# Four transformer layers on one core: rows that carry the residual through the experts, moments and scales computed inside the expert stage, and projections that end before their last stores

### What is the reference?

```python
# x is (4 batches, 1024 tokens, 128 features), fp32
x = x + L0_attn(layernorm(x), ...)   # 16 heads of 8, causal
x = x + L0_ffn(layernorm(x), ...)    # 16 soft experts, 2 of them per token, and a shared one
x = x + L1_attn(layernorm(x), ...)   # 16 heads of 8
x = x + L1_ffn(layernorm(x), ...)    # mix of each token with the one ahead
x = x + L2_attn(layernorm(x), ...)   # 8 heads of 64, causal
x = x + L2_ffn(layernorm(x), ...)    # one of 8 experts per token, 512 rows per expert
x = x + L3_attn(layernorm(x), ...)   # two cosine maps per head
x = x + L3_ffn(layernorm(x), ...)    # one of 8 experts per token, 512 rows per expert

# both switch layers: a token is kept while its expert has fewer than 512 rows
h = relu(rows_of_expert @ W1 + b1)
y = (h @ W2 + b2) * gate_of_token    # put back to the token's place; a dropped token gets 0
```

### What was edited?

Slot rows grow from 130 to 258 floats, with the token's residual behind id and gate. `switch_experts` writes x to the output buffer early, and scatters result plus residual over it. Layer 2 then fetches x back; layer 3 is done. Moments, reciprocal deviations and the cosine scales are computed in layer 2's expert block. Projections no longer wait for their last stores: the next block's queue does, ahead of the loads that need them. The loads of q and k in layers 0 and 1 become half as many, each of longer rows, after a reordering of the weights.

```diff
@@ projections (layers 0, 1 and 3)
+class Stores:
...
+    def wait_all_but_last(self, sp):
+        for i in range(self.early):
+            sp.wait_ge(self.stored[i], self.last)
+        for i in range(self.v_early):
+            sp.wait_ge(self.v_stored[i], self.v_last)
+
+    def wait_last(self, sp):
...
-            for i in range(2 * NB):
-                sp.wait_ge(stored[i], 16 * (CHUNKS * ITEMS // (2 * NB)))
-            for i in range(4):
-                sp.wait_ge(v_stored[i], 16 * (CHUNKS // 4))
+            stores.wait_all_but_last(sp)
@@ project_cosine, cosine_attention
                 if c == 3:
-                    for i in range(RING):
-                        sp.wait_ge(stored[i], 16)
+                    stores.wait_first_batch(sp)
+                    operands.load_v(sp, 0, 0)
...
-            operands.load_v(sp, 0, 0)
...
+            stores.wait_last(sp)
@@ narrow attention (layers 0 and 1)
+PAIR_RUNS = ((0, 0, 3), (1, 3, 2), (2, 5, 1))
-                for op, dram, part in ((self.q, self.qs, qp), (self.k, self.ks, kp)):
-                    src = dram[b, part, g * 32:(g + 1) * 32, :].rearrange("(e h r) t -> h r e t", e=2, h=2)
-                    sp.dma_start(op[g][r0:r0 + 8, :, :], src[half, :, :, :]).then_inc(self.qk_loaded[g], 16)
+                r0, f0 = half * HALF_ROWS + first * 8, g * 32 + half * 16
+                rows = self.ks[b, 0:count, f0:f0 + 16, :].rearrange("n (r e) t -> n r (e t)", e=2)
+                sp.dma_start(self.k[g][r0:r0 + count * 8, :, :].rearrange("p e t -> p (e t)"), rows).then_inc(self.qk_loaded[g], 16)
+                rows = self.qs[b, qp:qp + 1, f0:f0 + 16, :].rearrange("n (r e) t -> n r (e t)", e=2).to_broadcast([count, 8, 2 * T])
+                sp.dma_start(self.q[g][r0:r0 + count * 8, :, :].rearrange("p e t -> p (e t)"), rows).then_inc(self.qk_loaded[g], 16)
@@ rows
-ROW = D + 2
-TOKEN, GATE = D, D + 1
+ROW = 2 * D + 2
+TOKEN, GATE, REST = D, D + 1, D + 2
@@ row_attention (layer 2), and the like in cosine_attention (layer 3)
             for b in range(BATCH):
+                pool.wait_ge(spare_done, shape.place["y", b, 1] + 1)
+                if b >= 2:
+                    pool.wait_ge(sent[b - 2], 16 * KB)
+                nc.gpsimd.tensor_copy(xr[b % 2][:, :, REST:REST + D],
+                                      x[:, b * KB * D:(b + 1) * KB * D].rearrange("p (t d) -> p t d", d=D)).then_inc(rest_done, 1)
+                pool.wait_ge(rest_done, b + 1)
                 pool.wait_ge(slot_done, b + 1)
...
-                        nc.vector.tensor_tensor(kT[u % 2][:, half], spare_ps[:], pos[:, half], ALU.add).then_inc(spare_done, 1)
+                        nc.vector.scalar_tensor_tensor(out=kT[u % 2][:, half], in0=neg_pos[:, half], scalar=-shape.HD ** 0.5,
+                                                       in1=spare_ps[:], op0=ALU.mult, op1=ALU.add).then_inc(spare_done, 1)
@@ switch_experts (layers 2 and 3)
                 sp.dma_start(rows[e][:], slots[e * CAP:(e + 1) * CAP, :].rearrange("(n p) d -> p n d", p=P)).then_inc(rows_loaded[e], 16)
+                if e == 0:
+                    for b in range(BATCH):
+                        sp.dma_start(batch_of(out, b), batch_in(b)).then_inc(placed, 16)
+            sp.wait_ge(placed, 16 * BATCH)
             for e in range(E):
                 sp.wait_ge(returned_done[e], 16 * CPT)
-            for b in range(BATCH):
-                sp.dma_start(back[b][:].rearrange("p (n d) -> p n d", d=D),
-                             returned[b * T:(b + 1) * T, :].rearrange("(n p) d -> p n d", p=P)).then_inc(fetched[b], 16)
-            if out is not None:
+            if norms is not None:
                 for b in range(BATCH):
-                    sp.wait_ge(added, b + 1)
-                    sp.dma_start(out[b * T:(b + 1) * T, :].rearrange("(n p) d -> p n d", p=P),
-                                 x[:, b * KB * D:(b + 1) * KB * D].rearrange("p (n d) -> p n d", d=D)).then_inc(written, 16)
-                sp.wait_ge(written, 16 * BATCH)
+                    sp.dma_start(batch_in(b), batch_of(out, b)).then_inc(fetched[b], 16)
...
+            def rows_out(e, t):
...
+                nc.vector.scalar_tensor_tensor(out=res[e % 3][:, t, :], in0=fresh, scalar=rows[e][:, t, GATE:GATE + 1],
+                                               in1=rows[e][:, t, REST:REST + D], op0=ALU.mult, op1=ALU.add).then_inc(res_done, 1)
+            def moments(b, mv):
+                dve.wait_ge(fetched[b], 16)
+                for t in range(KB):
+                    tile = b * KB + t
+                    ins = nc.vector.bn_stats(stats[:, t, :], x[:, tile * D:(tile + 1) * D])
+                then(ins)
+                for t in range(KB):
+                    ins = nc.vector.bn_aggr(mv[:, b * KB + t, :], stats[:, t, :])
+                then(ins)
+            def deviations(mv, rstd):
...
+            if scales is not None:
+                scales.by_vector(dve)
@@ four_layers
-                layer_stats(nc, "n3", x, mv, rstd, stats=stats)
-                cosine_scales(nc, "s3", a["L3_raw"], a["L3_delta_col"], a["L3_delta_row"], a["L3_gain"], a["L3_sign"], a["L3_lambdas"],
-                              factors, neg_lambda)
...
-                switch_experts(nc, "f3e", x, weights, sent, slots[1], results[1], ident, None, out)
+                switch_experts(nc, "f3e", x, weights, sent, slots[1], out, ident)
```

More of the change, by code:

```diff
@@ L114, in apply_norm, with __init__, wait_first_batch, project @@
     return ins
-def project(nc, name, src, mv, rstd, wq, wk, wv, qs, ks, vs, ident, load_early, gain=None, qk_bias=None, v_bias=None, fresh=None):
+class Stores:
+    def __init__(self, nc, ctx, name, items, ring, late, v_shape, v_ring, v_late):
+        self.stored = [nc.alloc_semaphore(f"{name}_stored{i}") for i in range(ring)]
+        self.v_stored = [nc.alloc_semaphore(f"{name}_v_stored{i}") for i in range(v_ring)]
+        self.early, self.v_early = ring - late, v_ring - v_late
+        self.parts = [ctx.enter_context(nc.sbuf_tensor(f"{name}_late_parts{i}", [P, 3, CH], BF16)) for i in range(late)]
+        self.values = [ctx.enter_context(nc.sbuf_tensor(f"{name}_late_values{i}", v_shape, FP32)) for i in range(v_late)]
+        self.items, self.last, self.v_last = items, 16 * (CHUNKS * items // ring), 16 * (CHUNKS // v_ring)
+    def wait_first_batch(self, sp):
+        for i in range(2 * self.items):
+            sp.wait_ge(self.stored[i], 16)
+        for i in range(2):
+            sp.wait_ge(self.v_stored[i], 16)
+    def wait_all_but_last(self, sp):
[4 more added lines that the diff above has]
+    def wait_last(self, sp):
+        for i in range(self.early, len(self.stored)):
+            sp.wait_ge(self.stored[i], self.last)
+        for i in range(self.v_early, len(self.v_stored)):
+            sp.wait_ge(self.v_stored[i], self.v_last)
+def project(nc, name, src, mv, rstd, wq, wk, wv, qs, ks, vs, ident, load_early, stores, gain=None, qk_bias=None, v_bias=None, fresh=None):
     NB, ITEMS = 4, 2
@@ L137, in project @@
         rem = [sb(f"rem{i}", [P, CH]) for i in range(NB)]
-        parts = [sb(f"parts{i}", [P, 3, CH], BF16) for i in range(2 * NB)]
-        v_sb = [sb(f"v_sb{i}", [P, CH]) for i in range(4)]
+        parts = [sb(f"parts{i}", [P, 3, CH], BF16) for i in range(NB)] + stores.parts
+        v_sb = [sb(f"v_sb{i}", [P, CH]) for i in range(2)] + stores.values
         stats, eps, std, trial = sb("stats", [P, TILES * 6]), sb("eps", [P, 1]), sb("std", [P, TILES]), sb("trial", [P, TILES])
@@ L148, in project @@
         stats_done, mv_done, std_done, root_step = (sem(n) for n in ("stats_done", "mv_done", "std_done", "root_step"))
-        stored = [sem(f"stored{i}") for i in range(2 * NB)]
-        v_stored = [sem(f"v_stored{i}") for i in range(4)]
+        stored, v_stored = stores.stored, stores.v_stored
         n_loads = 3 + sum(a is not None for a in (gain, qk_bias, v_bias))
@@ L566, in row_attention @@
         xr = [sb(f"xr{i}", [P, KB, ROW]) for i in range(2)]
-        xrT = [sb(f"xrT{c}", [P, CH]) for c in range(2)]
+        xrT = [natT[:, 2 + c, :] for c in range(2)]
         std = sb("std", [P, KB])
@@ L598, in _ @@
         def _(sp):
-            for tile, dram in ((w_q, a["L2_Wq"]), (w_k, a["L2_Wk"]), (w_v, a["L2_Wv"]), (pos, a["pos"]), (neg_pos, a["neg_pos"]),
+            for tile, dram in ((w_q, a["L2_Wq"]), (w_k, a["L2_Wk"]), (w_v, a["L2_Wv"]), (neg_pos, a["neg_pos"]),
                                (mask, a["mask_low"])):
@@ L604, in _ @@
                 sp.dma_start(tile[:], dram).then_inc(late_loaded, 16)
+            scales.load(sp)
             sp.wait_ge(turned[1], shape.beats)
@@ L789, in spare @@
                     act.wait_ge(spare_ready, k + 1)
-                    nc.scalar.activation(xrT[c][:], spare_ps[:], ACT.Copy).then_inc(spare_done, 1)
+                    nc.scalar.activation(xrT[c], spare_ps[:], ACT.Copy).then_inc(spare_done, 1)
                 elif kind == "l":
@@ L1165, in _ @@
```

(127 more changed lines are left out.)

124 lines of the change are left out of this document (71 added, 53 removed).

### What does the profiler show before the change?

The page is one execution under the profiler, slowest core; times in us unless marked ns, Lnnn a source line. Parts: engine busy times, 40 slices in busy tenths (PEclk is TensorE's granted clock), DMA queues, the critical chain, the costliest instruction groups (busy, mean ns, idle before and its releaser), DMA issues. The chain is left out here.

```text
span 3535.6 us, 51616 instructions
## 1 busy us (share of the span) xinstructions
PE 2986.0 (84%) x18322; PEld 1205.8 (34%) x18322; DVE 2621.1 (74%) x6082; ACT 2145.3 (61%) x2740; POOL 473.1 (13%) x717
## 2 busy tenths in 40 slices
PE   5999997896999999996799998967359998989856
PEld 2333333443122222224355555545322222222224
DVE  6999983666999999956566666641778888888861
ACT  2566663323377777783455555532369989989842
POOL 2000001333000000004000000003221010100213
PEclk7899998998699999997899999978679999999978
DMA  5443202243211111000000000011263222231022
GB/s 147 59 102 68 34 13 49 54 92 107 35 23 22 27 26 25 12 1 5 31 1 1 1 7 6 2 54 48 91 141 54 33 29 29 32 39 23 14 68 71
DMA packets 172978, 148.30 MB, mean 42 GB/s; under 512 B 79672, under 2 KB 130632, under 8 KB 172720
## 3 DMA queue, kind: packets, MB, share of 16 engines
q1 hardware_dynamic: 168624, 137.21, 19.6%
q0 software_dynamic: 4096, 7.78, 0.7%
HBM read 95.13 MB, written 49.68 MB: 41 GB/s over the span
## 5 line engine op out<-in xcount | busy, mean ns | idle before, releaser
L1324 ACT ACTIVATE a_probs<-a_scores 128x1024 f32<-128x1024 f32 (+3 forms) x896 | 791.4, 932 | 372.1 <-PE a_scores L1206 234.2
L1347 DVE TENSOR_REDUCE a_part_max<-a_slot_ps 128x1 f32<-128x512 f32 x1280 | 798.3, 683 | 32.5 <-PE a_slot_ps L1184 31.0
L2329 DVE TENSOR_TENSOR a_probs<-a_logit_ps,a_gate 128x1024 f32<-128x1024 f32 x512 | 602.2, 1219 | 102.2 <-ACT a_gate L2135 100.5
L1184 PE MATMUL a_slot_ps<-a_k_op,a_q_op 48*128 48x512 bf16 (+3 forms) x1792 | 579.6, 380 | 92.4 <-PEq L123 30.7
L2140 ACT ACTIVATE a_probs<-a_probs 128x2048 f32<-128x2048 f32 x256 | 488.0, 1906 | 8.3 <-DVE a_probs L2329 8.1
L1206 PE MATMUL a_scores<-a_q_op,a_k_op 51*128 51x512 bf16 (+3 forms) x1792 | 453.1, 361 | 7.1 <-ACT a_probs L1324 6.1
L1226 PE MATMUL a_o_ps<-a_probs,a_v_op 128*32 128x512 f32 (+3 forms) x3584 | 438.6, 561 | 1.2 <-ACT a_o_sb L1311 0.6
L1184 PEld LDWEIGHTS a_slot_ps<-a_k_op,a_q_op 48*128 48x128 bf16 x1792 | 150.3, 94 | 695.1 <-DVE a_part_max L1347 468.9
L2030 PE MATMUL a_logit_ps<-space 96*128 96x512 bf16 x1024 | 304.9, 389 | 71.1 <-DVE a_probs L2329 63.2
L2135 ACT ACTIVATE a_gate<-a_diff_ps 128x1024 f32<-128x1024 f32 x256 | 261.4, 1021 | 58.9 <-PE a_diff_ps L2030 51.5
L2043 PE MATMUL a_o_ps<-a_probs,a_v_op 128*32 128x512 f32 x2048 | 274.6, 608 | 6.5 <-DVE a_o_sb L2322 3.1
(11 more groups left out here) (432 smaller groups left out, 3922.8 us busy)
## 6 DMA issues: line engine op xcount, KB each, us to landing
e_coef<-coef_dram SPq DMA_DIRECT2D x16, 1024.0 KB, 10.0
a_q_op<-scratch_q SPq DMA_DIRECT2D x384, 32.0 KB
a_k_op<-scratch_k SPq DMA_DIRECT2D x384, 32.0 KB
scratch_q<-p_parts SPq DMA_DIRECT2D x24, 384.0 KB, 3.3
scratch_k<-p_parts SPq DMA_DIRECT2D x24, 384.0 KB, 3.6
space<-scratch_k SPq DMA_DIRECT2D x192, 32.0 KB
space<-scratch_g SPq DMA_DIRECT2D x192, 32.0 KB
space<-scratch_q SPq DMA_DIRECT2D x192, 32.0 KB
```

What stands on the lines that cost most here:

```text
L1184: nc.tensor.matmul(out[:, 0:width], q_op[g][r0:r0 + MAX_ROW, e, qt * P:(qt + 1) * P], k_op[g][r0:r0 + MAX_ROW, e, kh * CH:kh * CH + width] ...
L1324: nc.scalar.activation(probs[gs % NB][:, 2 * e:2 * e + 2, off:CH], scores[e][:, :, off:CH], ACT.Exp, scale=scale).then_inc(probs_done, 1)
L1347: nc.vector.tensor_reduce(part_max[u % 2][:, kh, col:col + 1], slot[:, 0:w], axis=AX.X, op=ALU.max).then_inc(slot_done, 1)
L2329: nc.vector.tensor_tensor(probs[gs % 4][:, m, :, :], logit_ps[m][:], gate[gs % 2][:], op) \
```

### How long did it take before?

| what | us |
|---|---|
| median time | 3531.19 |
| profiled execution, its own time | 3537.41 |
| its span in the trace | 3535.6 |
| PE, DVE, ACT, POOL busy | 2986.0, 2621.1, 2145.3, 473.1 |
| layer 0 projection's last store issued | 62.05 |
| layer 2: last slot scatter issued / first row load issued | 2399.42 / 2403.43 |
| layer 2: first / second transposition of expert rows | 2407.03 / 2414.67 |
| layer 3 projection's last store issued, and the attention's block entered | 2604.00, 2609.92 |
| layer 3: last result scatter landed, first fetch issued | 3518.73, 3518.81 |
| mean DMA rate over the span | 41 GB/s |

### Faster or slower?

The edit saved 1.1% of the run time.

| | before | after |
|---|---|---|
| median time, us | 3533.68 (4 runs, 3528.46 to 3539.48) | 3495.07 (4 runs, 3492.52 to 3498.41) |
| ratio to before | | 0.9892, 95% interval 0.9879 to 0.9904 |
| profiled execution, its own time, us | 3537.41 | 3495.15 |
| its span, us | 3535.6 | 3493.4 |
| mean granted TensorE clock | 0.927 | 0.933 |

The kernel is 38.6 us faster, 1.1%. The page of the kernel after shows no engine with less to do: PE's busy time went from 2986.0 to 2983.0 us, DVE's from 2621.1 to 2623.4. What went is idle time. More bytes are moved, not fewer: 155.78 MB against 148.30. The median of before is that of four runs here, 3533.68 us, where three runs had given 3531.19.

The account below looks back on a forecast made before the run. Stage interiors were taken as bound by PE, DVE and ACT, with all engines waiting for transfers at the seams. Removing 42 us there and adding 8 us at the expert stages gives minus 34 us: 3497 us, range 3480 to 3512.

Parts of the forecast that it names:

- The end: After layer 3's last scatter lands at 3518.7 us: fetch, add and write-out up to 3535.6 all go, 16.9 us.
- results that leave tile by tile: At the kernel's end, results leave one tile at a time, about 0.9 us sooner.
- The passage from layer 2 to layer 3: Between first fetched batch (2486.9 us) and projection start (2512.5): projection starts near 2500 instead, 12.5 us less.
- The projections' ends: Last store's issue to attention: 2.5 us off in layers 0 and 1 each, 7 us in layer 3.
- The experts' start: Expert stages of layers 2 and 3: second rows come later, 3 us, plus 1 us for longer first rows; 8 us added.
- The longer rows: Expert stages of layers 2 and 3: the first rows, twice as long, add 1 us in each.
- GpSimd's copies lie off the path: GpSimd's copies were taken to lie off the path; no time was added for them.
- Stages left alone: Interiors of the stages, bound by PE, DVE and ACT: the change leaves them nearly alone, with no term in the sum.
- The way to slower: Layers 0 and 1: reshaped q and k loads land 2 us late in 32 units, 64 us, about 3561 us; slower 0.03.

### Why the prediction held, and which of its steps missed

The main cause is that the places where stages meet, and where nearly every engine stood waiting for transfers or for a small block, became shorter: in the traces the end by 14.8 us, the passage from layer 2 to layer 3 by 11.9, the passages from projection to attention by 7.4, 2.3 and 1.4. Against them stand 3.5 us of later and slower expert stages. That is 34.3 us net, of the 42.2 by which the spans differ and the 38.6 by which the medians do. Put back one at a time, the three parts cost 15.7 us (the end), 10.6 (the passage between the layers) and 17.9 (the waits for the stores; 10.4 where short loads of q and k came back with them). The forecast was 34 us less than the 3531.19 us then measured, 3497 us; the kernel takes 3495.07.

That the forecast came so near is in part luck. It took away 42.3 us where the traces show 37.8, and it added 8 us for the expert stages where they show 3.5. Both terms were 4.5 us too large, and the two errors cancelled.

- **The end, forecast at 16.9 us and 0.9 for results that leave tile by tile.** The mechanism holds: with fetch, add and write-out put back for layer 3 the kernel took 3510.79 us, 15.7 more, and its tail 24.2 us against 10.4. The term was too large by 3 us, though. It took all that stands behind the last scatter's landing, but not all of that goes. In the changed kernel the last scatter starts at 3488.41. A scatter landed 2.2 us after its start (3516.54 to 3518.73 before), so this one is there at an estimated 3490.6, and 2.8 us remain to the end of the span at 3493.4. Results that leave tile by tile did come some 0.7 us sooner: from PE's end to the last landing it was 8.3 us before, and is an estimated 7.6.
- **The passage from layer 2 to layer 3, forecast at 12.5 us.** It measured 11.9. With deviations and scales put back into blocks of their own the kernel took 3505.64 us, 10.6 more, and the stretch was 7.4 us longer. The largest single piece is the scales' block of 9 us, 5 of them spent on six small loads that nothing hid.
- **The projections' ends, forecast at 7, 2.5 and 2.5 us in layers 3, 0 and 1.** They measured 7.4, 1.4 and 2.3. With all waits put back the kernel took 3513.0 us, 17.9 more; with the short loads of q and k put back too, 3505.43 us, where short loads alone gave 3494.57. The waits alone are thus worth 10 to 11 us by the medians, and 13.1 by the three passages in the traces, close to the 12 forecast. Layer 0 missed because the forecast left the queue's own time out of it: long loads made the last store's issue end 0.6 us later than before (63.73 against 63.12), and they held the stores back.
- **The experts' start, forecast to cost 8 us.** This is the step that failed: "those rows come some 10 us after the first, while the second transposition follows the first by 7.6 us: I add 3 us, and 1 us for the longer first rows, twice". The second transposition came 7.9 us after the first in layer 3, against 7.3 before, and 8.4 against 7.6 in layer 2: 0.6 and 0.8 us more and not 3. PE's waits for the second rows were 0.70 and 1.22 us. The expert matmuls of both layers together became 0.4 us longer. Even this is not shown to be the price of the writes: with layer 3's fetch put back, and so no writes of x ahead of its rows, the distance was 7.98 us, as the first expert's eight first matmuls took 6.18 us at a granted clock of 0.56 instead of 5.26 at 0.67. The forecast had taken the landing time of a whole fetch of that size, and what counts is how long the queue takes to issue the writes, 5.3 to 5.9 us, which is less than the first expert's work. The writes do hold up the rows once they are more than that: with them doubled the second transposition came 15.22 us after the first, and the kernel took 3509.15 us.
- **The longer rows, forecast at 1 us in each layer.** The gaps ahead of the experts grew by 0.7 and 2.4 us. In layer 3 the first rows took 4.3 us to come instead of 2.9, and 0.9 us more passed between the last routing matmul and the first of the last four scatters (5.9 us against 5.0). There GpSimd copies the residual into the slot rows while DVE does its small steps, two of which got 0.44 and 0.29 us longer. That GpSimd's copies lie off the path therefore missed in layer 3, by that 0.9 us. All seven profiles with the copy show the two long steps, and the one without it does not.
- **Stages left alone, forecast as unchanged.** They are 8 us shorter in the one pair of traces: 2.0 in layer 1's mixing, 2.9 in layer 2's attention, 1.7 in layer 3's projection, 1.3 in the rest. The first is not the change: the same code took 73.5 to 79.0 us in eight kernels, at granted clocks of 0.76 to 0.84. The projection took 81.2 to 82.9 us in the seven kernels that share its code, against 82.9 before, so its 1.7 us can't be told from that variation. For the 2.9 us the eight profiles don't settle it. A group of 32 matmuls took 6.69 us in the one profile of before and 3.84 in the seven others, with a granted clock of 0.50 (1.2 GHz) for its first 3 us before and 1.00 (2.4 GHz) throughout after. PE had worked alike ahead of the group, 7.5 us of 11.0 before and 7.9 of 11.4 after. No run shows why the clock stood low there in the kernel before. These 8 us stand in no term of the forecast.
- **The way to slower, late loads of q and k.** It did not occur. Short loads and long ones gave 3494.57 and 3495.07 us, which can't be told apart. PE waited for q only ahead of the first unit of each of the two layers, in gaps of 11.8 and 13.6 us that are those of the passages above.

The Trainium skill, page "DMA: Bandwidth & Descriptors", section "Rules for kernel authors", advises to issue a DMA early and wait on its semaphore late. The three passages agree: the same stores are made, and some 10 us come from where they are awaited. The same section states that the outermost dimension of a transfer bounds how many DMA engines carry it, so that a leading broadcast of a few copies keeps it on as many. The longer loads of k and q have an outermost dimension of two or three, and for q it is such a broadcast. If so, few engines would carry them, and the stores behind them on those engines would be held up. The traces show the stores landing in 5.9 us instead of 3.6, but no run here shows which engines carried what.

### What carries over to other kernels?

Look for the stretches in which no engine works, and put every small block and every wait on a store there to the test: can it run, or be awaited, under work that is there anyway. A transfer put ahead of others in a queue costs little as long as its issue time fits into the work at hand (waits of 0.7 and 1.2 us for 5.3 to 5.9 us of issue, beside some 7 us of work), and about all of itself beyond that (a second such set made the waits 8.1 and 8.4 us). Compare the issue time and that work, not the landing time. Judge two parts of a change together when they share a queue, since here the long loads cost some 7 us where the early waits were still in place, and nothing that could be measured where they were gone.

### What did the runs show of the hardware?

- Half as many transfers did not make the queue's work half as long. A 32 KB load took 0.30 us to issue and those of 64 and 96 KB 0.60 to 0.73. One unit's loads held the queue for 8.2 us before (69.4 to 77.6) and for 7.5 us after (67.4 to 74.9).
- Stores of 256 KB land in 5.3 to 5.9 us beside the long loads and 3.6 to 3.8 beside the short ones, with the same number of bytes loaded.
- At the last routing of layer 3 two small steps of DVE took 0.63 and 0.61 us, where the kernel before had taken 0.19 and 0.32. First the kernel before, then the changed one. The scatter stands beside the steps in both; GpSimd's copy, queued behind it, is new.

```profile
3427.47 0.97 POOL L2182 DMA_INDIRECT slots<-a_xr,a_slot_in  x1 [0.30 <-issue]
...
3427.89 0.19 DVE L1821 TENSOR_TENSOR a_prefix<-a_prefix,a_carry 128x32 f32<-128x32 f32 x1
3428.12 0.32 DVE L1822 COPY a_carry<-a_prefix 128x8 f32<-128x8 f32 x1
```

```profile
3397.66 0.97 POOL L2225 DMA_INDIRECT slots<-a_xr,a_slot_in  x1 [0.30 <-issue]
...
3398.02 0.63 DVE L1857 TENSOR_TENSOR a_prefix<-a_prefix,a_carry 128x32 f32<-128x32 f32 x1
3398.62 0.64 POOL L2219 COPY a_xr<-x_sb 128x512 f32<-128x512 f32 x1
3398.69 0.61 DVE L1858 COPY a_carry<-a_prefix 128x8 f32<-128x8 f32 x1
```

  The Trainium skill, page "SBUF — State Buffer", section "Who interferes with whom", states that DVE and GpSimd share a pair of ports under an exclusive lock, and that a tensor_tensor with both inputs in SBUF contends with GpSimd's reads. The traces agree in part: in the changed kernel the first step ends within 0.02 us of the scatter beside it, and the second within 0.04 us of the copy. But before the change the same first step took 0.19 us in the middle of the same scatter, so the scatter alone did not hold it up. Which of GpSimd's accesses did is not shown.
